# Masked graph attention on one core: row blocks of the three middle stages doubled to 1024 rows, masks in a ring of 13 slots, one transpose transfer per tile

**Profile.** One profiled execution on the slowest core, in us unless ns is written; L12 is line 12 of the kernel. 1 busy time (PEld: TensorE's weight loads), 2 busy tenths in 40 slices (PEclk: granted clock), 3 DMA queues, 4 the chain that ended last, 5 costly groups with the idle time before them and its releaser, 6 DMA issues.

```text
span 633.1 us, 21010 instructions
## 1 busy us (share of the span) xinstructions
PE 547.1 (86%) x8455; PEld 522.6 (83%) x8455; DVE 565.7 (89%) x932; ACT 537.8 (85%) x943; POOL 13.7 (2%) x22
## 2 busy tenths in 40 slices
PE   4996957999799799989999789979997989997991
PEld 3464857999699799989999789978987989997991
DVE  3679999987989999899989998999989998989883
ACT  1579678988799979997999889997999799979952
POOL 2000000000000000000000000000000000001000
PEclk9998878999999899997999899989999999997996
DMA  8866899694988689678887698769766898402000
GB/s 247 251 167 175 193 240 273 140 210 94 204 204 176 161 200 218 191 175 184 180 184 214 167 195 217 185 159 204 188 174 171 199 215 192 84 11 68 2 3 34
DMA packets 122392, 106.81 MB, mean 169 GB/s; under 512 B 72633, under 2 KB 85433, under 8 KB 122301
## 3 DMA queue, kind: packets, MB, share of 16 engines
q1 hardware_dynamic: 118080, 101.28, 67.3%
q10 hardware_dynamic: 4224, 4.19, 2.0%
HBM read 84.41 MB, written 4.26 MB: 140 GB/s over the span
## 4 chain that ended last, share of the span: by engine, by line
issue 98%; POOL 1%; ACT 0%; POOLq 0%; DVE 0%
POOL own L337 0%; ACT y L526 0%; POOL rstd L344 0%; POOLq L347 0%; POOL own L335 0%; POOL ident L328 0%; POOL ones L331 0%; DVE shift L723 0%; POOLq L344 0%; POOLq L337 0%; POOL wlr L332 0%; POOLq L329 0%; POOL ident L329 0%; POOL half L333 0%; POOLq L340 0%
## 5 line engine op out<-in xcount | busy, mean ns | idle before, releaser
L377 PE MATMUL acc<-store_parts,bits 128*128 128x130 f16 x8192 | 489.8, 224 | 61.1 <-DVE bits L656 40.4
L377 PEld LDWEIGHTS acc<-store_parts,bits 128*128 128x128 fp8e4 x8192 | 484.1, 100 | 67.4 <-issue 67.4
L496 ACT ACTIVATE sgn<-slb,slr 128x512 int8<-128x512 f32 x674 | 428.0, 720 | 4.7 <-ACT y L526 4.7
L656 DVE SCALAR_TENSOR_TENSOR bits<-sgn,mask 128x1024 uint32<-128x1024 uint32 x128 | 156.5, 1223 | 28.7 <-ACT sgn L496 21.9
L642 DVE TENSOR_SCALAR sgn<-slb,nsr 128x512 uint8<-128x512 f32 x286 | 123.6, 482 | 0.0
L662 DVE TENSOR_SCALAR bits<-bits 128x1024 uint32<-128x1024 uint32 x128 | 88.3, 690 | 0.3
L619 DVE TENSOR_SCALAR adj_by<-adj_in 128x2048 uint8<-128x2048 int32 x64 | 78.4, 1225 | 0.5 <-DMA mask<-adj_by 0.5
L511 ACT ACTIVATE scratch<-acc,cn 128x130 f32<-128x130 f32 x128 | 46.0, 362 | 10.8 <-PE acc L377 10.8
L482 ACT ACTIVATE sgn<-slb,slr 128x512 int8<-128x512 f32 x64 | 40.4, 709 | 2.2 <-DVE bits L656 2.2
L520 ACT ACTIVATE y<-y 128x1024 f32<-128x1024 f32 (+2 forms) x9 | 8.7, 962 | 33.5 <-DVE y L692 33.5
L344 POOL TENSOR_TENSOR rstd<-var,half 128x4 f32<-128x4 f32 x8 | 9.7, 1211 | 612.4 <-DVE var L719 612.4
(11 more groups left out here) (70 smaller groups left out, 175.5 us busy)
## 6 DMA issues: line engine op xcount, KB each, us to landing
adj_in<-in_adj SPq DMA_DIRECT2D x128, 512.0 KB, 4.9
slb<-sl_rows SPq DMA_DIRECT2D x32, 256.0 KB, 4.4
bits<-in_x SPq DMA_DIRECT2D x8, 512.0 KB, 8.8
xin<-in_x SPq DMA_DIRECT2D x8, 512.0 KB, 5.2
out<-y ACTq DMA_DIRECT2D x8, 512.0 KB, 4.5
mask<-adj_by SPq DMA_TRANSPOSE x128, 4.7
wts<-in_L_gnn_W SPq DMA_DIRECT2D x1, 256.0 KB, 2.8
y<-in_L_gnn_a_l SPq DMA_DIRECT2D x1, 128.0 KB, 4.0
```

The lines of the kernel that those rows point to most:

```text
L377: last = nc.tensor.matmul(acc[:, bank, col:col + PW], by[i][:, q, b, s, :], parts[:, QB * k + q, b, h, i, :], start=first, stop=final, ski ...
L496: last = nc.scalar.activation(to[:, q, b, :], slb[:, h, :], ACT.Sign, bias=slr[:, QB * k + q, b, H + h:H + h + 1])
L656: nc.vector.scalar_tensor_tensor(out=pairs[k][1], in0=sgn[:, k, :], scalar=FLIP, in1=m, op0=ALU.bitwise_xor, op1=ALU.bitwise_and).then_inc ...
```

**Starting point.**

| | before |
|---|---|
| median of 3 runs | 634.07 us |
| the profiled execution | 634.91 us, span 633.1 us |
| TensorE matmul busy | 547.1 us (86%) |
| VectorE busy | 565.7 us (89%) |
| ScalarE busy | 537.8 us (85%) |
| DMA queue q1 | 118,080 packets, 101.28 MB, 67.3% of 16 engines' span |
| idle of TensorE before L377 ended by VectorE's L656 | 40.4 us |
| idle of VectorE before L656 ended by ScalarE's L496 | 21.9 us |

**Reference program.**

```python
mask = A + jnp.eye(n, dtype=A.dtype) > 0          # A: 4096 x 4096 int32
Wh = (H @ W).reshape(n, N_HEADS, D_K)             # H = x: 4096 x 256
sl = jnp.einsum('nhd,hd->nh', Wh, a_l)
sr = jnp.einsum('nhd,hd->nh', Wh, a_r)
e = jax.nn.leaky_relu(sl[:, :, None] + sr.T[None, :, :], negative_slope=NEG_SLOPE)
e = jnp.where(mask[:, None, :], e, -jnp.inf)
alpha = jnp.nan_to_num(jax.nn.softmax(e, axis=2), nan=0.0)
out = jnp.einsum('nhm,mhd->nhd', alpha, Wh).reshape(n, OUT_DIM)
out = jax.nn.elu(out)
x = _layernorm(x + out, axis=-1)
```

**Patch.**

- Blocks 1 to 3 of five are 1024 rows wide (blocks 0 and 4 stay at 512). A wide unit has 8 steps; a step covers 512 source nodes and 1024 rows, so it has again 64 matmuls and 1024 words per mask pass, but its comparisons are 4 of 128x1024 in place of 8 of 128x512. ScalarE takes 102 of the 128 comparisons of a wide block, VectorE 26; before it was 91 and 37 of 128 for each block of 512 rows.
- The mask is a ring of 13 slots of two tiles (the same bytes as 26 tiles; before 16), and the early tensors lie in slots used later. Casts are placed by a table: 8 in the second half of block 0, 20 in block 1, 16 in block 2, 8 in block 3, none in block 4.
- One transposing DMA per tile in place of two.
- Sums of a wide unit lie in 6 of 8 PSUM banks, which rotate; in the first step of a wide unit TensorE waits at its seventh row tile for the sums of the unit before to be taken. S and U matmuls signal their ends apart, and the S bytes' reuse waits for S alone.
- The sums of a wide unit are scaled in 8 pieces after one comparison, and added in 3 passes and one.

The core of the diff:

```diff
-    SHARE = ((6, 6, 6, 5), (6, 6, 6, 5), (6, 6, 6, 5), (6, 5, 6, 5))
-    SHARE_LAST = ((6, 6, 6, 5), (5, 5, 6, 5), (5, 5, 4, 5), (5, 5, 5, 5))
-    K_SCALE, K_ADD = 2, 3
+    ROWS = (BLK, 2 * BLK, 2 * BLK, 2 * BLK, BLK)
+    STEPS = tuple(NQ * r // BLK for r in ROWS)
+    HALVES = tuple(r // BLK for r in ROWS)
...
+    RING = 13
+    GRP = 2 * P
+    SHARE_FIRST = ((8, 8, 8, 8), (8, 8, 8, 8), (6, 6, 6, 6), (6, 6, 6, 6))
+    SHARE_WIDE = ((3, 3, 3, 3, 3, 4, 3, 3), (4, 4, 3, 4, 3, 3, 3, 3), (3, 4, 4, 3, 3, 3, 3, 3), (3, 3, 3, 3, 3, 3, 3, 3))
+    SHARE_LAST = ((6, 6, 6, 5), (6, 6, 6, 5), (5, 5, 5, 5), (5, 5, 4, 5))
+    CASTS = {0: dict(zip(range(8, 16), range(12, 20))),
+             1: {**dict(zip(range(4), range(20, 24))),
+                 **dict(zip((5, 7, 9, 11, 13, 15, 17, 19, 20, 22, 24, 25, 27, 28, 30, 31), range(24, 40)))},
+             2: dict(zip((1, 3, 5, 7, 9, 11, 13, 15, 17, 19, 21, 23, 26, 27, 29, 30), range(40, 56))),
+             3: dict(zip((2, 5, 8, 11, 14, 17, 20, 23), range(56, 64))),
+             4: {}}
...
-        mask = sb("mask", [P, 2, NB, BLK], U32)
+        mask = sb("mask", [P, RING, WORDS], U32)
...
-        acc = pb("acc", [P, 6, 512], F32)
-        tb = pb("tb", [P, 2, 512], F32)
+        acc = pb("acc", [P, 8, 512], F32)
...
+        def sums(c, h, s, i):
+            if HALVES[c] == 1:
+                return 4 * (h % 2) + 2 * (1 - i) + s // 3, PW * (s % 3)
+            return (6 * (H * (c - 1) + h) + 3 * (1 - i) + s // 3) % 8, PW * (s % 3)
...
-                by = adj_by[:, q % 2, :].bitcast(U16).rearrange("p (g m) -> p g m", g=2)
-                to = mask[:, c & 1, q, :].bitcast(U16).rearrange("p (b g n) -> p b g n", b=SUB, g=2)
-                for g in range(2):
-                    sp.dma_start_transpose(to[:, :, g, :], by[:, g, :]).then_inc(mask_landed[q % 2], 16)
+                if n % 2 == 0 and slot >= RING:
+                    c = max(c for c in range(NC) if SLOT0[c] <= slot - RING)
+                    sp.wait_ge(signs_ready, step(c, H - 1, slot - RING - SLOT0[c]) + 1)
+                sp.sem_inc(mask_free, 1)
+                to = mask[:, slot % RING, BLK * (n % 2):BLK * (n % 2) + BLK].bitcast(U16).rearrange("p (t n) -> p t n", n=P)
+                sp.dma_start_transpose(to, adj_by[:, n % 2, :].bitcast(U16)).then_inc(mask_landed[n % 2], 16)
...
+            def multiply(c, h, k, i, opened):
+                by = bits[:, step(c, h, k) % NQ, i].bitcast(F8).rearrange("p (v g b t j) -> p v b g t j", v=2, g=2, b=SUB, t=2)
+                wide = HALVES[c] == 2
+                for s in range(SUB * HALVES[c]):
+                    bank, col = sums(c, h, s, i)
+                    if wide and k == 0 and s == 6:
+                        if i == 1:
+                            pe.wait_ge(d_scaled, H * c + h)
+                        else:
+                            pe.wait_ge(acc_free, H * c + h)
...
+            def wide_unit(c, h):
+                opened = set()
+                for k in range(STEPS[c]):
+                    minus(c, h, k, opened)
+                    plus(c, h, k, opened)
...
+                for i in range(mine):
+                    q, b = column(c, k, i)
+                    last = nc.scalar.activation(signs_of(c, h, k, i, I8), sl_cols(c, h), ACT.Sign,
+                                                bias=slr[:, q, b, H + h:H + h + 1])
...
+                if between is not None and not HALVES[c] == HALVES[between[0]] == 1:
+                    for s in range(SUB * HALVES[between[0]]):
+                        scale_d(*between, s)
```

More of the change, by code:

```diff
@@ L70, in sem @@
             return ctx.enter_context(nc.semaphore(name))
[L73 to L75 removed]
+        own = sb("own", [P, 2, SUB, P // 2], U32)
         half = sb("half", [P, SUB], F32)
[L77 to L78 removed]
         slr = sb("slr", [P, NB, SUB, 2 * H], F32)
@@ L196, in share @@
         def share(c, h, k):
-            return (SHARE_LAST if isinstance(c, int) and c == NB - 1 else SHARE)[h][k]
+            return SHARES[c][h][k]
         def sums_of(c, h, k, usual, late):
-            if isinstance(c, int) and c == 0:
+            if c == 0:
                 return late.get((h, k))
@@ L239, in load_res, with load_adj @@
-            def load_res(c):
-                src = x.rearrange("(c s p) d -> c p s d", p=P, s=SUB)[c]
+            def load_adj(n):
+                c = max(c for c in range(NC) if 2 * SLOT0[c] <= n)
+                k, half = divmod(n - 2 * SLOT0[c], 2)
+                q, z = (2 * k + half, HALF0[c]) if HALVES[c] == 1 else (k, HALF0[c] + half)
+                if n >= 2:
+                    sp.wait_ge(bytes_ready, n - 1)
+                rows_of = adj[z * BLK:(z + 1) * BLK, q * BLK:(q + 1) * BLK].rearrange("(g p r) m -> g p r m", g=2, r=2)
+                for g in range(2):
+                    sp.dma_start(adj_in[:, n % 2, 2 * g:2 * g + 2], rows_of[g]).then_inc(adj_loaded[n % 2], 16)
@@ new lines, in load_sl, with load_res @@
+            def load_sl(c, h, past=None):
+                if past is not None:
+                    sp.wait_ge(cmp_act, past)
+                    sp.wait_ge(cmp_dve, past)
+                first = HALF0[c] * BLK
+                src = sl_rows[h:h + 1, first:first + ROWS[c]]
+                sp.dma_start(sl_of(c, h), src.to_broadcast([P, ROWS[c]])).then_inc(sl_loaded[h], 16)
+            def load_res(z):
+                if z >= 1:
+                    sp.wait_ge(sum_done, z)
+                src = x.rearrange("(c s p) d -> c p s d", p=P, s=SUB)[z]
@@ L255, in _ @@
             store_rows(0, 0, 1)
-            load_adj(0, 0)
+            load_adj(0)
             sp.wait_ge(rows_stored[0], 16)
             load_sl(0, 0)
-            load_adj(0, 1)
+            load_adj(1)
             for h in range(1, H):
                 load_sl(0, h)
[L262 to L265, removed]
+            for n in range(8):
+                load_adj(n + 2)
+                turn_mask(n)
+                if n == 3:
                     store_rows(1, 1, NB)
@@ L269, in _ @@
             sp.wait_ge(slr_copied, NB)
[L270 to L315, removed]
+            for n in range(8, 24):
+                load_adj(n + 2)
+                if n == 16:
+                    sp.wait_ge(parts_ready, NB)
+                turn_mask(n)
+                if n == 13:
+                    load_sl(1, 0, step(0, 2, 0))
+                if n == 21:
+                    load_sl(1, 1, step(1, 0, 0))
@@ new lines, in _ @@
+            for n in range(24, 40):
+                load_adj(n + 2)
+                turn_mask(n)
+                if n == 26:
+                    load_sl(1, 2, step(1, 1, 0))
+                    load_res(1)
+                if n == 29:
+                    load_sl(1, 3, step(1, 2, 0))
+                if n == 33:
+                    load_sl(2, 0, step(1, 3, 0))
+                if n == 39:
+                    load_sl(2, 1, step(2, 0, 0))
+            for n in range(40, 56):
+                load_adj(n + 2)
+                turn_mask(n)
+                if n == 43:
+                    load_sl(2, 2, step(2, 1, 0))
+                if n == 44:
+                    load_res(2)
+                if n == 47:
+                    load_sl(2, 3, step(2, 2, 0))
+                if n == 49:
+                    load_res(3)
+                if n == 51:
+                    load_sl(3, 0, step(2, 3, 0))
+                if n == 55:
+                    load_sl(3, 1, step(3, 0, 0))
@@ new lines, in _ @@
+            for n in range(56, NT):
+                if n + 2 < NT:
+                    load_adj(n + 2)
+                turn_mask(n)
+                if n == 58:
+                    load_sl(3, 2, step(3, 1, 0))
+                    load_res(4)
+                if n == 60:
+                    load_sl(3, 3, step(3, 2, 0))
+                if n == 62:
+                    load_res(5)
+            for h in (0, 1):
+                load_sl(4, h, step(3, 3, 0))
+            for h in (2, 3):
+                load_sl(4, h, step(4, 0, 0))
@@ L318, in _ @@
+            load_res(6)
+            load_res(7)
         @block.gpsimd
@@ L352, in _ @@
         def _(pe):
-            def unit(c, h, between=()):
-                u = H * c + h
+            def multiply(c, h, k, i, opened):
[8 more added lines that the diff above has]
+                            pe.wait_ge(acc_free, H * c + h)
+                        pe.sem_inc(step_begun, 1)
+                    if c == NC - 1 and h == 0 and k == 0 and i == 0 and s == 0:
+                        pe.wait_ge(d_scaled, H * c)
+                        pe.sem_inc(step_begun, 1)
+                    for q in ((k,) if wide else (2 * k, 2 * k + 1)):
+                        v = s // SUB if wide else q % 2
+                        for b in range(SUB):
+                            first = k == 0 and bank not in opened
+                            opened.add(bank)
+                            last = nc.tensor.matmul(acc[:, bank, col:col + PW], by[:, v, b, s % SUB // 2, s % 2, :],
```

(157 more changed lines are left out.)

217 lines of the change are left out of this document (114 added, 103 removed).

**Forecast.** TensorE was to become the bound of the wide blocks, with VectorE and ScalarE nearly equal. From 634 us, 43.5 saved in three wide blocks and 8 given back at the front made 598.5, predicted as 599 us, 8 in 10 between 584 and 619.

**After the run.** New time over old: 0.972, so faster.

The kernel after takes 616.91 us, the median of 4 runs (614.61 to 618.78), against 634.52 us before; the ratio is 0.972, 95% interval 0.9677 to 0.9763. That is 17.6 us less, where 35 were forecast.

The account below looks back on a forecast made before the run.

Parts of the forecast that it names:

- its main term: Middle of the kernel: three wide blocks save 3 x 14.5 = 43.5 us.
- the baseline: Middle blocks before: a block of 512 rows takes 70 us, two such blocks 140 us.
- A wide block takes 125.5 us.: Each wide block: TensorE's 119.4 us of matmuls with some 5% lost to waits gives 125.5 us.
- The floor: TensorE in a wide block: 2048 matmuls don't shrink, at 58.3 ns each they take 119.4 us.
- the loss at free PSUM banks: Start of each wide unit: TensorE waits for free PSUM banks, the main part of some 5% lost to waits.
- ScalarE's 131.0 us of comparisons become 117.1.: ScalarE per wide block: 102 double comparisons of 1148 ns replace 182 of 720 ns.
- at most 121 us: VectorE per wide block: 26 double comparisons replace 74, at least 10.6 us off 131.4.
- The front: Block 0's second half and block 1's first steps: 12 casts stall 0.9 us each, part hidden, 8 us lost.
- DMA can't go faster than 6.9 us a tile, 638 us: Up to block 1's end: 28 tiles need 193 us where compute gives 157; time near 638 us; slower 0.06.
- The last block and the tail stay: Last block and tail: no change in time forecast.

**Why the prediction was half right.**

**What made it faster.** Two things that the change brought along beside the wide blocks carry most of the gain. With the loops of the middle blocks written out and the epilogue's steps set further apart, and nothing else, the kernel before goes from 635.2 to 621.0 us, 14.1 of the change's 17.6 us. From there the wide blocks, the ring of masks and the rotating PSUM banks with comparisons of still 512 columns lead to 626.1 us, 5 us worse; comparisons of 1024 columns take 9.2 us off again, to 616.9 us. These steps are differences of medians, each kernel compared with the kernel before on the same chip, and they hold in this order. The other order, the kernel after with its loops and its old epilogue put back, was not measured.

In the trace the same shows at TensorE. In the six middle blocks of the kernel before it stopped 3.6 to 4.2 us at each of five turns of its device loop, 19.3 us in all, and 18.3 us for masks; the kernel after has neither in its wide blocks, but loses 27.8 us there at PSUM banks that are not yet free, 21.1 for VectorE's add and 6.7 for ScalarE's scaling.

**The forecast.** It said 599 us (584 to 619): the direction was right, the time lies inside the range near its upper end, and the gain was 17.6 us and not 35. That it lies inside the range is in part luck: the 14.1 us of the written-out loops and the spread epilogue stand in no term of the sum, and the wider comparisons, its main term, gave 9.2 us where 43.5 were forecast for the wide blocks.

- **The step that failed is the baseline.** The forecast took 70 us for a block of 512 rows, 140 for two, from a window that was 70 us wide by choice; the 70 us a block in the description of the profile before come from the same window. The window held 1061 matmul records and a block has 1024: 70 x 1024 / 1061 = 67.6 us. The six middle blocks took 402.7 us, not 420. That alone is 17 us of gain that was never there.
- **"A wide block takes 125.5 us."** Three took 384.5 us, 128.2 each, so 8 us in all were missed. The floor was right (TensorE 119.4 us forecast, 118.5 to 119.3 us busy), the loss at free PSUM banks was named but put too low, at 5% of 119.4 us: measured 7%. TensorE idles 21.1 us at the start of units for VectorE's add and 6.7 us for ScalarE's scaling. Part of it is the new order of the epilogue: VectorE stands 4.7 and 5.7 us at a divide for a normalisation that ScalarE does one step later. With that normalisation one step earlier the kernel takes 610.65 us. The longest stop, 9.4 us in the first wide block, does not come from that divide: with the normalisation earlier it is still 9.1 us.
- **"ScalarE's 131.0 us of comparisons become 117.1."** The length of a double comparison was right, 1148 ns forecast and 1152 measured, but the saving was not: back to back one of 512 costs 0.63 us and one of 1024 costs 1.06, so 182 x 0.625 - 102 x 1.057 = 6 us fall away and not 13.9. ScalarE's busy time per wide block went from 125.1 to 119.8 us on average. Sums of mean durations overcount what these engines spend.
- **VectorE "at most 121 us"** for a wide block: 104.8 to 120.4 us measured, right. Its load no longer binds, but the place of its add in the order still does, by the 21.1 us above.
- **The front.** 8 us were forecast to be lost, 4.9 us were (2.0 before the first aggregation matmul, 2.9 in the first block); VectorE's wait for landed masks is 7.9 us in all. The 9.4 us stop in the first wide block comes behind some of these casts and waits and is not counted in the 4.9. With two transposes per tile in place of one the kernel takes 617.8 us, the same: the single transfer decides nothing.
- **The rival "DMA can't go faster than 6.9 us a tile, 638 us"** fell. A busy share of 0.79 was no limit: the 28 adjacency tiles from the middle of block 0 to the end of the first wide block were cast 5.8 us apart on average (from 114.92 to 272.59 us), four of them 4.5 us apart, and the DMA share over the first wide block is 0.94.
- **"The last block and the tail stay"**: they got 2.8 us shorter (1.6 in the last 512 rows, 1.2 behind them). With the loops written out and the epilogue spread alone, the last 512 rows got 4.5 us shorter.
- **What the forecast did not see**: TensorE stopped 3.9 us on average at each of five turns of its device loop, 19.3 us in all, with half clock for 5.6 us behind the first one, and ScalarE waited 33.5 us for the divides, in sums that stood in the list of waits. Taken away alone they gave 4.9 and 2.6 us, as if they were slack beside busy engines; taken away together 14.1. The forecast had the right sign with a cause that carries the smaller part.

What stays open: why the two give more together than the sum, what it would bring to scale and add the sums of the wide units one step earlier (not measured: the add would then overwrite sums that the divide of the same step still reads), and which part of the 5 us the wide blocks cost at the front and which at the PSUM banks; by TensorE's marks, the wide blocks with comparisons of 512 against the kernel before with both side effects, the first 512 rows end 2.0 us later, the middle is 3.7 us longer and the last block 1.5 us longer.

**What to carry to other kernels.**

Take the time of one period of a loop from the work it holds, never from the width of a window that looks like it. What one instruction costs in a row is read from a run of them in the timeline, since the mean of a group counts the overlap twice. And before a large restructuring is credited with its gain, put the small things that came with it (written-out loops, other places of the epilogue) into the old kernel by themselves and together.

**What the runs showed of the hardware.**

- TensorE stopped 3.6 to 4.2 us at each of the five turns of a device loop whose body holds 1024 matmuls and their weight loads; over the 6 us behind these stops the granted clock was 0.52 to 0.75. VectorE and ScalarE showed no stop of that size at theirs: VectorE's idle time for no visible reason before its adjacency add, at the head of its body, is at most 0.7 us in six times. Written out, TensorE's five stops were gone.
- With one stop of 0.8 to 1.2 us in it, a stretch of 1024 aggregation matmuls (128x128 fp8 weights, 130 columns of fp16) took 59.0 to 59.4 us; at a granted clock of 1.00, 56 of them passed in 3.0 us, 54 ns each.
- VectorE's double comparison, 747 ns after 482, takes 0.66 us in a row against 0.40, so a double one saves 0.13 us.
